# Finer pieces of dt, B and C in the first unit of a selective-scan kernel

**Profile.** How to read it: one execution, slowest core, us unless ns; L and a number is a source line. 1 busy time by engine, 2 the same in 40 slices (tenths; PEclk the granted TensorE clock), 3 DMA queues, 4 the chain that set the end, 5 groups by cost and what they waited for, 6 DMA issues and landing times.

```text
span 323.1 us, 3998 instructions
## 1 busy us (share of the span) xinstructions
PE 256.0 (79%) x1160; PEld 127.2 (39%) x1160; DVE 297.2 (92%) x329; ACT 244.5 (76%) x527; POOL 260.7 (81%) x146
## 2 busy tenths in 40 slices
PE   2766987658963997978897979879794869989984
PEld 1222432113421433534453335434441336536774
DVE  3778998999999999999999999999999799999873
ACT  2477789757876689698979988888888586646675
POOL 0066677578639999899999999999999997997581
PEclk9979799989997899999999999999999797999999
DMA  3691570920083002730083207410561000100003
GB/s 40 150 211 32 121 176 19 208 65 0 18 196 81 2 1 57 172 72 25 0 182 81 65 3 156 104 32 2 113 148 32 3 0 0 32 3 1 0 2 97
DMA packets 19261, 21.85 MB, mean 68 GB/s; under 512 B 6112, under 2 KB 15144, under 8 KB 19240
## 3 DMA queue, kind: packets, MB, share of 16 engines
q1 hardware_dynamic: 18520, 21.05, 28.9%
q10 hardware_dynamic: 720, 0.56, 0.9%
HBM read 2.72 MB, written 2.10 MB: 15 GB/s over the span
## 4 chain that ended last, share of the span: by engine, by line
POOL 43%; issue 16%; DVE 14%; PE 11%; ACT 8%; SPq 4%; DMA 2%; DVEq 0%; POOLq 0%; ACTq 0%
POOL product L905 21%; DVE states L1183 6%; POOL qh_norm L952 5%; DVE db L1163 4%; POOL qh_magic L932 4%; POOL qh_norm L927 3%; SPq L514 3%; ACT ps_decay L574 2%; POOL qx_norm L938 2%; PE ps_f L1606 2%; POOL qx_magic L932 1%; POOL qx_norm L927 1%; POOL dtx L913 1%; POOL xq L946 1%; PE ps_f L1569 1%
## 5 line engine op out<-in xcount | busy, mean ns | idle before, releaser
L905 POOL TENSOR_TENSOR product<-states,c_rep 128x1024 f32<-128x1024 f32 x59 | 128.0, 2186 | 17.7 <-DVE states L1183 17.2
L574 ACT ACTIVATE ps_decay<-dt_rep,aneg 128x512 f32<-128x512 f32 x128 | 86.8, 691 | 26.8 <-DVE states L1183 18.8
L1183 DVE TENSOR_TENSOR_SCAN states<-ps_decay,db 128x512 f32<-128x512 f32 x64 | 75.0, 1203 | 0.3
L1163 DVE SCALAR_TENSOR_TENSOR db<-ps_b,bbc_rep,dt_rep 128x2048 f32<-128x2048 f32 x31 | 72.1, 2326 | 1.6 <-PE ps_b L1527 1.6
L1183 DVE TENSOR_TENSOR_SCAN states<-ps_decay,states,db 128x512 f32<-128x512 f32 x54 | 66.6, 1261 | 1.0 <-ACT ps_decay L574 1.0
L1521 PE MATMUL ps_prep<-u_feat,wbc_rep 128*128 128x512 f32 x56 | 33.7, 685 | 11.4 <-ACT c_rep L650 11.3
L1527 PE MATMUL ps_b<-u_feat,wbc_rep 128*128 128x512 f32 x64 | 37.0, 662 | 5.4 <-DVE db L1163 4.9
L564 ACT ACT_TABLE_LOAD x26 | 33.4, 1283 | 0.5
L1485 PE MATMUL ps_y<-product,gather 128*32 128x512 f32 x248 | 32.2, 610 | 0.8 <-POOL product L905 0.8
L1569 PE MATMUL ps_f<-gate_t,xq_t 128*128 128x352 f32 x48 | 18.7, 514 | 8.4 <-ACT hidden L657 7.0
L650 ACT ACTIVATE c_rep<-ps_prep,bbc_rep 128x512 f32<-128x512 f32 x28 | 19.2, 686 | 7.0 <-PE ps_prep L1521 6.9
(11 more groups left out here) (256 smaller groups left out, 493.0 us busy)
## 6 DMA issues: line engine op xcount, KB each, us to landing
dt_rep<-dtx SPq DMA_DIRECT2D x124, 128.0 KB, 2.4
x_tok<-in_L_attn_x SPq DMA_DIRECT2D x8, 256.0 KB, 3.1
out<-y_out SPq DMA_DIRECT2D x7, 256.0 KB, 2.3
dt_rep<-dtx ACTq DMA_DIRECT2D x4, 128.0 KB, 3.7
out<-y_out SPq DMA_DIRECT2D x2, 128.0 KB, 1.8
hidden<-in_L_ffn_w_down SPq DMA_DIRECT2D x1, 176.0 KB, 3.5
x_feat<-in_L_attn_x SPq DMA_DIRECT2D x8, 0.5 KB, 2.2
hidden<-in_L_ffn_w_gate SPq DMA_DIRECT2D x1, 128.0 KB, 2.9
```

The costliest lines, as they stand in the source:

```text
L574: nc.scalar.activation(ps_decay[BANK_OF[i]][:], dt_rep[p][:, c, 0, :], ACT.Exp, scale=aneg[:, c, m:m + 1]).then_inc(decay_done, 1)
L905: nc.gpsimd.tensor_tensor(in_turn(product[:, j % PRODUCTS]), in_turn(groups(s, 2 * j, 2)), in_turn(over(c_rep[p][:, j // SET_PAIRS, :], 2) ...
L1163: nc.vector.scalar_tensor_tensor(out=db[m % DB][:], in0=over(ps_b[:], QUADS), scalar=bbc_rep[:, 0, m:m + 1], in1=dt_rep[p][:, :, 1, :], op ...
L1183: nc.vector.tensor_tensor_scan(out=groups(s, k, 1)[:, 0, :], data0=ps_decay[BANK_OF[s.at(GROUPS, k)]][:], data1=db[k // QUADS % DB][:, k % ...
```

**Old kernel.**

| | before |
|---|---|
| time, median of 3 runs | 324.28 us (324.09 to 324.43) |
| profiled execution: its time, its span | 324.9 us, 323.1 us |
| VectorE busy | 297.2 us (92%) |
| GpSimd busy | 260.7 us (81%) |
| TensorE busy | 256.0 us (79%) |
| ScalarE busy | 244.5 us (76%) |
| granted TensorE clock, mean | 0.962 |

**Task.**

```python
# attention part: a selective scan, per channel d (128) and state n (16)
u  = silu(conv3(x))                       # three taps along the sequence
B, C = split(u @ W_bc + b_bc, 2)          # 16 columns each
A  = -exp(A_log)
dt = softplus((u @ W_dt + b_dt) @ W_dtp + b_dtp)
dA = exp(A[d, n] * dt[t, d]);  dB = B[t, n] * x[t, d] * dt[t, d]
h[t] = dA * h[t-1] + dB                   # one recurrence along t for each (d, n)
y[t, d] = sum_n C[t, n] * h[t, d, n]
x = layernorm(x + y + x * Dcoeff)
# feed-forward part: inputs and weights quantized to FP4 in blocks of 16
hid = silu(q(x) @ q(w_gate).T) * (q(x) @ q(w_up).T)
out = layernorm(x + q(hid) @ q(w_down).T)
# x: 4 sequences of 1024 x 128, float32; hidden width 352
```

**Modification.** Only the first unit is touched. Its dt_rep copies of quarters 0 and 1 are now split between the two queues: of each quarter two copies come from SyncE's queue and two from ScalarE's, quarter 0 first. Quarters 2 and 3 remain with SyncE. The db of the first set is made in four parts of one quarter, each ahead of its own scan. The C of sets 0 to 2 get banks of their own (ps_y, ps_f1, ps_f2) and the fourth uses ps_y again. The second set's B goes into ps_f1 instead of ps_b and stands ahead of the conv matmuls of the second unit; it waits for the second C to be taken out of that bank. On ScalarE the table load moves ahead of the first C, decay 0 ahead of the second C, and the fourth C from step 0 into the head.

```diff
--- before.py
+++ after.py
@@ -339,6 +339,7 @@
         last_up = (ps_f2, ps_decay[2], ps_f2, ps_decay[2])
         last_turn = (ps_decay[1], ps_decay[2], ps_decay[2], ps_decay[1])
         last_order = (0, 1, 3, 2)
+        first_c, first_b = (ps_y, ps_f1, ps_f2, ps_y), (ps_b, ps_f1)
         last_down = (ps_f1, ps_f2, ps_y, ps_decay[0])
 
 
@@ -377,7 +378,7 @@
         conv_done = sem("conv_done")
         head_c = sem("head_c")
         head_c_done = sem("head_c_done")
-        db_half = sem("db_half")
+        db_quarter = sem("db_quarter")
         w_magic_done = sem("w_magic_done")
         w_code_order = sem("w_code_order")
         selectors = sem("selectors")
@@ -505,12 +506,12 @@
             load(Unit(1), 1)
             load_halo(Unit(1), 1)
 
-            def replicate(a, o, quarters=range(QUADS)):
+            def replicate(a, o, quarters=range(QUADS), states=range(STATES)):
 
                 sp.wait_ge(dt_out, a.at(1, 1))
                 sp.wait_ge(dtx_done, a.at(1, 1))
                 for c in quarters:
-                    for n in range(STATES):
+                    for n in states:
                         sp.dma_start(dt_rep[o][n * E:(n + 1) * E, c], dtx[c * E:(c + 1) * E]).then_inc(dt_in[c], 16)
 
             def store(h, o):
@@ -533,7 +534,8 @@
                 if h is not None:
                     store(h, 1 - p)
 
-            replicate(Unit(0), 0, (0, 2, 3))
+            replicate(Unit(0), 0, (0, 1), (0, 2))
+            replicate(Unit(0), 0, (2, 3))
 
             def tail(f, g, h, p):
                 store(h, p)
@@ -594,20 +596,23 @@
                 nc.scalar.activation(dtx[:, 0, :], ps_prep[:], ACT.Softplus, bias=bz[:]).then_inc(dt_out, 1)
                 act.wait_ge(dtx_done, 1)
                 act.wait_ge(dt_out, 1)
-                for n in range(STATES):
-                    act.dma_start(dt_rep[0][n * E:(n + 1) * E, 1], dtx[E:2 * E]).then_inc(dt_in[1], 16)
+                for c in range(2):
+                    for n in (1, 3):
+                        act.dma_start(dt_rep[0][n * E:(n + 1) * E, c], dtx[c * E:(c + 1) * E]).then_inc(dt_in[c], 16)
+                tables(EXP_LN)
                 act.wait_ge(selectors, 1)
                 c_of_first(0)
-                tables(EXP_LN)
                 act.wait_ge(scan_ready, 1 + STATES)
+                decay(a, 0, 0)
                 c_of_first(1)
-                for k in range(AHEAD):
+                c_of_first(2)
+                for k in range(1, AHEAD):
                     decay(a, k, 0)
-                c_of_first(2)
+                c_of_first(3)
 
             def c_of_first(m):
                 act.wait_ge(head_c, m + 1)
-                nc.scalar.activation(c_rep[0][:, m, :], ps_y[:], ACT.Identity,
+                nc.scalar.activation(c_rep[0][:, m, :], first_c[m][:], ACT.Identity,
                                      bias=bbc_rep[:, 1, m:m + 1]).then_inc(head_c_done, 1)
 
             def setup_weights(slot):
@@ -756,8 +761,6 @@
                     if at:
                         decay(*at)
                     if first:
-                        if k == 0:
-                            c_of_first(3)
                         if k == FIRST["act x"]:
                             x_of(a, 1 - p)
                         if k == FIRST["act window"]:
@@ -1143,15 +1146,13 @@
                     else:
                         last.then_inc(w_magic_done, 1)
 
-            def half_times_b(part):
-
-                cs = slice(2 * part, 2 * part + 2)
+            def quarter_times_b(c):
+
                 dve.wait_ge(b_mm, 1)
-                for c in range(QUADS)[cs]:
-                    dve.wait_ge(dt_in[c], 16 * STATES)
+                dve.wait_ge(dt_in[c], 16 * STATES)
                 nc.vector.scalar_tensor_tensor(
-                    out=db[0][:, cs], in0=over(ps_b[:], 2), scalar=bbc_rep[:, 0, 0:1], in1=dt_rep[0][:, cs, 1, :],
-                    op0=ALU.add, op1=ALU.mult).then_inc(db_done if part else db_half, 1)
+                    out=db[0][:, c], in0=ps_b[:], scalar=bbc_rep[:, 0, 0:1], in1=dt_rep[0][:, c, 1, :],
+                    op0=ALU.add, op1=ALU.mult).then_inc(db_done if c == QUADS - 1 else db_quarter, 1)
 
             def times_b(s, m, p):
                 dve.wait_ge(b_mm, s.at(SETS, m + 1))
@@ -1161,7 +1162,7 @@
                 if s.beyond(1) or m >= DB:
                     dve.wait_ge(scan_done, s.at(GROUPS, QUADS * (m - DB + 1)))
                 nc.vector.scalar_tensor_tensor(
-                    out=db[m % DB][:], in0=over(ps_b[:], QUADS), scalar=bbc_rep[:, 0, m:m + 1], in1=dt_rep[p][:, :, 1, :],
+                    out=db[m % DB][:], in0=over((first_b[m] if not s.beyond(1) and m < 2 else ps_b)[:], QUADS), scalar=bbc_rep[:, 0, m:m + 1], in1=dt_rep[p][:, :, 1, :],
                     op0=ALU.add, op1=ALU.mult).then_inc(db_done, 1)
 
             def scan(s, k, p):
@@ -1176,8 +1177,8 @@
                 elif s.beyond(2):
                     dve.wait_ge(product_done, s.at(PAIRS, (k - ring - GROUPS) // 2 + 1))
                 dve.wait_ge(decay_done, s.at(GROUPS, k + 1))
-                if k < 2 and not s.beyond(1):
-                    dve.wait_ge(db_half, 1)
+                if k < QUADS - 1 and not s.beyond(1):
+                    dve.wait_ge(db_quarter, k + 1)
                 else:
                     dve.wait_ge(db_done, s.at(SETS, k // QUADS + 1))
                 nc.vector.tensor_tensor_scan(
@@ -1249,8 +1250,8 @@
             def step(b, a, s, f, g, h, p):
                 first = not s.beyond(1)
                 for k in range(GROUPS):
-                    if k == 2 and first:
-                        half_times_b(1)
+                    if 0 < k < QUADS and first:
+                        quarter_times_b(k)
                     if k == 4 and first:
                         times_b(s, 1, p)
                     for m, slot in enumerate(AT["dve db"]):
@@ -1420,7 +1421,7 @@
 
 
             head()
-            half_times_b(0)
+            quarter_times_b(0)
             run(step, tail)
 
 
@@ -1442,19 +1443,25 @@
                 nc.tensor.matmul(ps_prep[:], wz[:], u_feat[0][:], start=True, stop=True).then_inc(prep_mm, PREP_MM - 1)
                 pe.wait_ge(selectors, 1)
                 spread_b(a, 0, 0)
-                for m in range(3):
+                for m in range(SETS):
                     c_of_first(m)
 
             def c_of_first(m):
-                if m:
-                    pe.wait_ge(head_c_done, m)
-                nc.tensor.matmul(ps_y[:], wbc_rep[:, 1, m], u_feat[0][:], start=True, stop=True).then_inc(head_c, 1)
+                if m == SETS - 1:
+                    pe.wait_ge(head_c_done, 1)
+                nc.tensor.matmul(first_c[m][:], wbc_rep[:, 1, m], u_feat[0][:], start=True, stop=True).then_inc(head_c, 1)
+
+            def second_b_of_first():
+
+                pe.wait_ge(head_c_done, 2)
+                nc.tensor.matmul(first_b[1][:], wbc_rep[:, 0, 1], u_feat[0][:], start=True, stop=True).then_inc(b_mm, 1)
 
             def setup_weights(slot):
 
                 if slot == 6:
                     pe.wait_ge(wq_ready, 1)
-                    pe.wait_ge(z_ready, 2)
+                    pe.wait_ge(head_c_done, 3)
+                    pe.wait_ge(db_done, 2)
                     for i, bank in enumerate((ps_f1, ps_f2)):
                         for j, (start, rows) in enumerate(CHUNKS):
                             last = nc.tensor.transpose(bank[:, start:start + rows],
@@ -1640,9 +1647,7 @@
                     if g is not None:
                         gate(g, k + GROUPS)
                     if first and k == 1:
-                        c_of_first(3)
-                    if first and k == 2:
-                        spread_b(s, 1, p)
+                        second_b_of_first()
                     for m, slot in enumerate(AT["pe B"]):
                         if slot == k and m == 0 and a is not None:
                             spread_b(a, m, 1 - p)
```

**Outcome.** The edit hardly moved the run time (-0.32%).

The changed kernel took 323.78 us (median of 20 runs, 322.58 to 325.44), the kernel before 324.73 us beside it (20 runs, 323.79 to 325.94): a ratio of 0.9968 with a 95% interval of 0.9955 to 0.9980, or 0.95 us less.

What follows compares the result with a forecast made beforehand. In the first unit the kernel was taken as bound by dt_rep's arrival, then by VectorE. Starting the second set's db 0.52 + 1.17 = 1.7 us earlier gave 324.28 - 1.7 = 322.6 us, range 322.1 to 323.8 us.

Steps and rivals of the forecast that it cites:

- The last copy stays put: First unit: SyncE still issues twelve copies one after another, so the last dt_rep landing stays at 24.83 us.
- The work behind it: First unit, after the last landing: one db quarter and one scan remain, so the second set's db starts 1.7 us earlier.
- The C banks and the early first quarter buy nothing more: First unit: separate C banks and early quarter 0 add no gain, since quarter 3 ends last.
- A shift at their start should reach the end: Later units: VectorE and GpSimd are busy 35.4 of 36 us on relative waits, so the 1.7 us lead carries through.
- The strongest way to the other side: First unit: quarter 3 delayed 2 us or equal new-order cost, plus 0.5 us for small db operations; near 325.1 us, slower 0.08.

Runs made afterwards that it cites:

- the filler: The changed kernel plus six unread matmuls on TensorE, three ahead of the second unit's conv and three between conv and z; 323.53 us, ratio 0.9958.
- the kernel before with a filler: The kernel before plus three unread matmuls in TensorE's first-unit idle stretches, one ahead of the first conv tap, two between conv and z; 325.02 us, ratio 1.0004.

**Why the prediction was right in its direction and too large in its size.**

The forecast was 322.6 us, 1.7 us under the 324.28 us known then, with a chance of 0.80 for faster by over 0.2%. The time fell, by 0.95 us of medians over 20 runs each (ratio 0.9968, 0.9955 to 0.9980). The time itself, 323.78 us, lies at the upper edge of the range of 322.1 to 323.8; 0.45 us of the distance to the forecast is the start, as the kernel before took 324.73 us in 20 runs. Start against start, 1.7 us were forecast and 0.95 measured.

**The main cause.** The last dt copy lands when it did, and less of VectorE's work is left behind it, so its work on the second set starts 1.56 us earlier (27.04 in place of 28.60 us). Of that lead about 0.3 us goes at the very end, and how much of the rest an execution keeps depends on where TensorE's half-clock stretches fall. In one trace of the changed kernel the z matmul of the second unit ran at half clock, 2.08 us long, the B behind it came 0.71 us late for VectorE, and the lead shrank to 0.49 us. In a second trace of the same kernel the half-clock stretch began about 3.5 us sooner (an estimate from the mean clocks of windows of 2 us), z took 1.12 us, and 1.49 us of lead went on. Those two executions took 324.85 and 322.52 us; 1.0 us of these 2.3 is the late B, 0.9 us a wait for the last unit's B near 278 us that only the first has, and the rest small steps between.

**The last copy stays put: right.** It was issued at 22.18 us in both kernels and landed at 24.95 us, forecast 24.83. SyncE issues twelve copies and ScalarE four in both kernels; only which ones they are has changed. By the Trainium skill, page "DMA: Bandwidth & Descriptors", section "Issuing engines are not separate DMA queues", issuing from several engines saves only the sequencer's time, as the copies share the same DMA engines; this trace fits, but does not test it, since neither queue carries fewer copies.

**The work behind it: right.** A quarter of db was put at 0.76 us and measured 0.75; one scan followed it in place of two. The lead was put at 1.7 us and measured 1.56; 0.12 us of the 0.14 that is missing is the later landing. ScalarE's window for the second unit was to move by about as much, and did: z, which waits for it, starts at 29.81 us in place of 31.37.

**"The C banks and the early first quarter buy nothing more": wrong.** With the quarters and the split copies alone, and C in one bank with the old orders on ScalarE and TensorE, the lead was 0.98 us. The first exponential then waits behind the second C, scan 0 starts at 20.57 instead of 19.09 us, and VectorE's own work, not the landing, sets the end. With the banks alone there was no lead (-0.04 us; 324.90 against 324.87 us). So 0.58 us of the lead come from the banks and the orders, and need the quarters. Here the forecast of the lead was lucky: it let scans 0 to 2 fit into the waits, and they do so only with the banks and the new orders. What the early first quarter buys by itself was not run.

**"A shift at their start should reach the end": the step that failed.** The forecast took nothing off the lead of 1.7 us on its way; of 1.56 us at the start, 0.95 us is found in the medians, and the two traces of the changed kernel end 0.05 and 2.38 us ahead of the kernel before's. In steady stretches the step held: from 63 to 100 us the lead of every kernel stood still to 0.02 us. Two things were put at nothing.

The first is TensorE, at which the forecast did not look. In the kernel before, the third set's B ended at 34.24 us, 0.15 us ahead of its reader at 34.39; that margin was in the trace. B and its reader come earlier together, as z waits for ScalarE's window and that for VectorE's scans. So the lead alone does not use up the margin, but a z of 2.08 us in place of 1.16 does: B was 0.71 us late. With z at full clock there was no wait, neither in the second trace of the changed kernel nor in one with unread matmuls in TensorE's idle stretches. There was none either with B moved ahead of z, but that execution then lost 0.60 us in unit 2, where z ran long (1.75 us from 49.34 us on). The unread matmuls in the kernel before gave no lead (325.02 against 324.92 us).

The second is the very end. VectorE's last operation waited 1.57 us in the changed kernel and 1.20 us in the kernel before, and about 0.3 us of the lead was gone at the end, in each of the five traces of kernels with the first db in four quarters and in none of the three with halves. Why is open. An estimate from both, where nothing else differs later: 1.56 us less 0.3 leaves about 1.25 us for an execution whose B comes in time, and about 0.2 us for one whose B is late as in the first trace (1.56 to 0.47 us by unit 2, then 0.3 at the end). The median gain of 0.95 us lies between them; what share of the executions has a late B is not known.

**The strongest way to the other side** named a cost in the new order of the second unit's preparation. A loss in the second unit's preparation came about in the first trace, 0.80 us at the third db and 0.27 us at the fourth, not the 2 us feared. It came with the clock and not with the order, as the second trace with the same order does not have it. Quarter 3 landed 0.12 us later, not 2 us.

The page "TensorE: Matmul & The Clock Gate" of the Trainium skill, section "What's actually happening", says that the activity window is free-running, so that one kernel meets it at another phase from run to run. The two traces of the changed kernel fit that: conv 2.81 us and z 2.08 us in the one, conv 4.20 us and z 1.12 us in the other.

**What stays open.** Each trace is one execution. That the spread of the changed kernel's time (322.48 to 325.44 us in 26 runs) comes from the clock's phase alone is argued from the traces; the places of its half-clock stretches in the other runs are not recorded. Only the mean clock is: the four longest of the 20 runs, the traced one among them, all have 0.962, the two shortest 0.970; where the clock fell a mean does not tell. The two comparisons of the change, 0.9968 (0.9955 to 0.9980) and 0.9938 (0.9918 to 0.9958, 6 runs), just touch, so its gain is about 1 to 2 us and not known closer; they were taken at different times, and the kernel before took 324.73 and 324.92 us beside them. That the filler speeds the changed kernel is not shown: 323.53 us in 9 runs lies between the changed kernel's own 322.80 and 323.78.

**What to carry to other kernels.**

When a change makes the busiest engine arrive sooner, look at each buffer that it reads next, at how long ahead of it the producer was done, and whether the producer moves with it: here it did, and still a margin of 0.15 us was none, since a producer on TensorE has to be reckoned at both clock levels (z 1.12 or 2.08 us). Follow the lead to the last store too, as the end can take some of it. Cut the work behind the last landing into pieces as small as the copies, and let nothing that waits for a shared bank stand ahead of the first piece (here 0.58 us). Before a gain of half a per cent is explained from one trace per kernel, take a second trace of the same kernel: here two executions of the same instructions differed by 2.3 us, more than the change.

**What the runs showed of the hardware.**

Half-clock stretches of TensorE moved between executions of one kernel: about 29 to 35.5 us in one trace of the changed kernel, about 25 to 29 us in the other (estimated from the mean clocks of windows of 2 us), with idle stretches of 3.25 and 3.27 us ahead of the conv. Nor did the length of one idle stretch decide: with B ahead of z, idle stretches of 3.19 and 2.46 us were followed by a clock of 1.00, and one of 1.94 us ahead of z in unit 2 by a fall to 0.50. A late one matters as much as the first. In the kernel before the granted clock was 0.50 in this window:

```profile
268.00:270.00 2.00, 2.00 (x11) 2.00 (x11) 2.00 (x4) 1.25 (x2) 1.61 (x2) 0.50 0.00 0
```

and VectorE then waited 0.77 us for the last unit's B, by its timeline in the kernel before:

```profile
277.98 2.35 DVE L1163 SCALAR_TENSOR_TENSOR db<-ps_b,bbc_rep,dt_rep 128x2048 f32<-128x2048 f32 x1 [0.77 <-PE ps_b L1527]
```

In the second trace of the changed kernel the clock was 1.00 in that stretch:

```profile
268.00:270.00 2.00, 2.00 (x18) 0.68 (x11) 2.00 (x2) 0.95 (x2) 2.00 (x1) 1.00 0.00 0
```

VectorE did not wait there, and the lead over that trace of the kernel before grew from 1.75 to 2.60 us; this step is 0.85 us of the 2.38 us between those two profiled executions. It is not work that the change saves: the kernel before with a filler, without a lead, does not wait there either. Whether a lead makes it likelier is not known. All four traces with a lead of 0.5 us or more at 269 us had a clock of 1.00 from 268 to 272 us and no such wait; of the four others three waited 0.77 to 0.79 us.
